# K times V in linear attention: one moving operand of 260 columns and two products in place of three

### What is the reference?

```python
q, k = relu(to_heads(q)), relu(to_heads(k))           # (B, 32, 32, N)
v_pad = jnp.pad(v, ((0, 0), (0, 0), (0, 1), (0, 0)), constant_values=1.0)
vk = jnp.einsum('bhen,bhdn->bhed', v_pad, k)          # K times V, and the sum of K
out = jnp.einsum('bhed,bhdn->bhen', vk, q)
out = out[:, :, :-1] / (out[:, :, -1:] + 1e-15)
```

### What does the change do?

The high and low parts of K and V become one tile with an axis of two. One matmul with K's high part as weights takes the high and low parts of V, 2 x 130 columns, as its moving operand, and writes them side by side in 260 columns of the bank. The product of K's low part with V's high part adds into the first 130 of them. At the first tile of a group the wide product comes first, at the others last. `head_blocks` copies the second 128 columns to SBUF, adds the first 128, and then applies the mask. The column of K's sum is taken from the first half alone, as V's low part there is zero.

```diff
--- before.py
+++ after.py
@@ -117,8 +117,8 @@
         g_var = m.sb("g_var", [P, ST])
         with ExitStack() as kv_only:
             kk = Tools(nc, kv_only, "attk")
-            kv_hi = kk.sb("kv_hi", [P, TT, 258], F32R)
-            kv_lo = kk.sb("kv_lo", [P, TT, 258], F32R)
+            kv = kk.sb("kv", [P, 2, TT, 258], F32R)
+            kv_hi, kv_lo = kv[:, 0], kv[:, 1]
             stage_raw = kk.sb("stage_raw", [P, 2, C])
             stage_pair = kk.sb("stage_pair", [P, 2, 2, C], F32R)
         q_hi = m.sb("q_hi", [P, 2, HALF], F32R)
@@ -140,6 +140,7 @@
         wp_stored, wp_in = m.sem("wp_stored"), [m.sem(f"wp_in{h}") for h in range(2)]
         kv_main, kv_hi_ready, kv_lo_ready = m.sem("kv_main"), m.sem("kv_hi_ready"), m.sem("kv_lo_ready")
         kv_free, vk_done, ones_set = m.sem("kv_free"), m.sem("vk_done"), m.sem("ones_set")
+        kvb_step = m.sem("kvb_step")
         kvb_made, kvb_hi_ready, kvb_lo_ready = m.sem("kvb_made"), m.sem("kvb_hi_ready"), m.sem("kvb_lo_ready")
         q_main, q_hi_ready, q_lo_ready = m.sem("q_main"), m.sem("q_hi_ready"), m.sem("q_lo_ready")
         nd_done, den_set, den_turned, o_done = m.sem("nd_done"), m.sem("den_set"), m.sem("den_turned"), m.sem("o_done")
@@ -438,7 +439,11 @@
                 vk = ps[:, 4 + g % 2, :]
                 dve.wait_ge(kvb_lo_ready, b * 8 + g)
                 dve.wait_ge(vk_done, b * 8 + g + 1)
-                dve.tensor_tensor(kvb[:, 0:P], vk[:, 0:P], mask[:], ALU.mult).then_inc(kvb_made, 1)
+                dve.tensor_copy(kvb[:, 0:P], vk[:, 130:258]).then_inc(kvb_step, 1)
+                dve.wait_ge(kvb_step, (b * 8 + g) * 2 + 1)
+                dve.tensor_tensor(kvb[:, 0:P], vk[:, 0:P], kvb[:, 0:P], ALU.add).then_inc(kvb_step, 1)
+                dve.wait_ge(kvb_step, (b * 8 + g) * 2 + 2)
+                dve.tensor_tensor(kvb[:, 0:P], kvb[:, 0:P], mask[:], ALU.mult).then_inc(kvb_made, 1)
                 dve.tensor_scalar(kvb[:, P:2 * P], mask[:], vk[:, P:P + 1], None, ALU.mult).then_inc(kvb_made, 1)
 
             def head_blocks_low(b, g):
@@ -991,8 +996,12 @@
                             pe.wait_ge(x1_ready, b * 8)
                     if g >= 2:
                         pe.wait_ge(kvb_made, (b * 8 + g - 1) * 2)
-                mm = product3(pe, ps[:, 4 + g % 2, 0:130], kv_hi[:, t, 0:P], kv_lo[:, t, 0:P],
-                              kv_hi[:, t, P:258], kv_lo[:, t, P:258], t == 0, t == TT - 1)
+                both = ps[:, 4 + g % 2, 0:260].rearrange("p (a n) -> p a n", a=2)
+                if t == 0:
+                    pe.matmul(both, kv_hi[:, t, 0:P], kv[:, :, t, P:258], start=True, stop=False)
+                mm = pe.matmul(ps[:, 4 + g % 2, 0:130], kv_lo[:, t, 0:P], kv_hi[:, t, P:258], start=False, stop=False)
+                if t:
+                    mm = pe.matmul(both, kv_hi[:, t, 0:P], kv[:, :, t, P:258], start=False, stop=t == TT - 1)
                 mm.then_inc(vk_done if t == TT - 1 else kv_free, 1)
 
             def query(b, u):
```

### What does the profiler show before the change?

How to read it: one execution, slowest core, us unless ns; L and a number is a source line. 1 busy time by engine, 2 the same in 40 slices (tenths; PEclk the granted TensorE clock), 3 DMA queues, 4 the chain that set the end, 5 groups by cost and what they waited for, 6 DMA issues and landing times. The chain is left out here.

```text
span 3342.7 us, 43509 instructions
## 1 busy us (share of the span) xinstructions
PE 3160.7 (95%) x17408; PEld 2750.3 (82%) x17408; DVE 1887.7 (56%) x2953; ACT 973.8 (29%) x1718; POOL 432.1 (13%) x254
## 2 busy tenths in 40 slices
PE   7999989999899999899995999989998999999998
PEld 6997789987799878899874787868876888778886
DVE  5226553367853578544755875687755886631111
ACT  3222223322233222322113553245512554111110
POOL 3333221200222102112110000100001000010000
PEclk9999999999999999999997999989999999999999
DMA  6766647664476554677536667856685766865552
GB/s 255 279 249 245 207 169 271 237 227 178 158 268 238 207 212 150 226 297 277 202 132 227 224 237 258 312 209 226 243 320 200 257 236 242 302 227 191 198 190 101
DMA packets 222999, 759.08 MB, mean 227 GB/s; under 512 B 18128, under 2 KB 116688, under 8 KB 171216
## 3 DMA queue, kind: packets, MB, share of 16 engines
q1 hardware_dynamic: 146640, 693.36, 56.1%
q10 hardware_dynamic: 70528, 46.15, 4.3%
q0 software_dynamic: 5632, 16.80, 1.3%
HBM read 580.05 MB, written 188.78 MB: 230 GB/s over the span
## 5 line engine op out<-in xcount | busy, mean ns | idle before, releaser
L58 PE MATMUL att_ps<-att_w,att_act_hi 128*128 128x256 f32 x2048 | 596.6, 291 | 0.0
L59 PE MATMUL att_ps<-att_w,att_act_hi 128*128 128x256 f32 x2048 | 582.1, 284 | 0.0
L60 PE MATMUL att_ps<-att_w,att_act_lo 128*128 128x256 f32 x2048 | 582.0, 284 | 0.0
L58 PE MATMUL mix_o_ps<-mix_down_w,mix_h_hi 128*128 128x512 f32 x1024 | 410.7, 401 | 45.5 <-issue 24.3
L58 PE MATMUL att_ps<-att_act_hi,att_w 128*128 128x512 f32 x1024 | 407.9, 398 | 21.3 <-issue 17.6
L58 PE MATMUL mix_hy_ps<-mix_xT_hi,mix_up_w 128*128 128x512 f32 x1024 | 402.4, 393 | 8.3 <-DVE mix_xT_lo L1639 8.3
L59 PE MATMUL mix_o_ps<-mix_down_w,mix_h_hi 128*128 128x512 f32 x1024 | 404.9, 395 | 0.0
L60 PE MATMUL mix_o_ps<-mix_down_w,mix_h_lo 128*128 128x512 f32 x1024 | 404.8, 395 | 0.0
L60 PE MATMUL att_ps<-att_act_hi,att_w 128*128 128x512 f32 x1024 | 403.0, 394 | 0.0
L59 PE MATMUL att_ps<-att_act_lo,att_w 128*128 128x512 f32 x1024 | 402.0, 393 | 0.0
L60 PE MATMUL mix_hy_ps<-mix_xT_hi,mix_up_w 128*128 128x512 f32 x1024 | 399.8, 390 | 0.0
(11 more groups left out here) (198 smaller groups left out, 5035.8 us busy)
## 6 DMA issues: line engine op xcount, KB each, us to landing
mix_up_w<-w_split SPq DMA_DIRECT2D x128, 1024.0 KB, 5.2
mix_down_w<-w_split SPq DMA_DIRECT2D x64, 2048.0 KB, 7.8
att_w<-w_att SPq DMA_DIRECT2D x52, 2048.0 KB, 7.9
w_split<-attk_stage_pair SPq DMA_DIRECT2D x64, 1024.0 KB, 4.8
attk_stage_raw<-w_ffn SPq DMA_DIRECT2D x64, 512.0 KB, 9.0
w_att<-att_w SPq DMA_DIRECT2D x12, 2048.0 KB, 11.8
att_xa<-x SPq DMA_DIRECT2D x32, 512.0 KB, 4.2
both_x<-w_kvqp SPq DMA_DIRECT2D x16, 1024.0 KB, 7.7
```

Source lines behind the costliest of these rows:

```text
L58: pe.matmul(out, w_hi, x_hi, start=start, stop=False)
L59: pe.matmul(out, w_hi, x_lo, start=False, stop=False)
L60: return pe.matmul(out, w_lo, x_hi, start=False, stop=stop)
```

### How long did it take before?

| | before |
|---|---|
| median of 3 runs | 3351.45 us (3342.51 to 3353.43) |
| profiled execution, its own time | 3344.48 us |
| its span | 3342.7 us |
| mean granted TensorE clock | 0.976 |
| PE, matmuls | 3160.7 us busy, 95%, 17408 instructions |
| PEld, weight loads | 2750.3 us busy, 82%, 17408 instructions |
| DVE (VectorE) | 1887.7 us busy, 56%, 2953 instructions |
| ACT (ScalarE) | 973.8 us busy, 29%, 1718 instructions |
| POOL (GpSimd) | 432.1 us busy, 13%, 254 instructions |

### What was expected?

The prediction took TensorE, paced by weight loads, to bound the changed stage. Saving 0.10 us in each of 256 groups, about 26 us, counted from 3351.45 us (three runs of before), gave 3326 us, range 3314 to 3342.

### What happened to the run time?

The edit saved 0.74% of the run time.

| | before | after |
|---|---|---|
| median, 6 runs each | 3343.39 us (3340.92 to 3353.43) | 3321.33 us (3315.78 to 3325.70) |
| ratio, 95% interval | | 0.9926 (0.9912 to 0.9940) |
| profiled execution | 3344.48 us | 3315.78 us |
| its span, mean granted clock | 3342.7 us, 0.976 | 3314.0 us, 0.979 |

The kernel is 0.74% faster. With the runs of before that went beside the experiments, the median of before is 3345.86 us (31 runs), so the gain is 3345.86 - 3321.33 = 24.5 us; by the six runs in the table it is 22.1 us between the medians, and the interval of the ratio allows 20 to 29 us. The prediction said 26 us.

What follows compares the result with a forecast made beforehand.

Steps and rivals of the forecast that it cites:

- TensorE sets the pace in this stage: In the changed stage TensorE was busy 169.58 of 170 us, so time taken off it should come off the end.
- Three products of 130 columns cost 0.33 us, the two new ones 0.23 us: Per K times V group, weight loads set the pace at 130 columns; 0.10 us less, about 26 us over 256 groups.
- The wide moving operand streams at full rate: In the K times V product, 260 columns were taken at the 256-column interval, about 0.122 us.
- The price feared: Moving operand jumping between far regions streams at half rate: 260 columns 0.24 us, group 0.35 us, kernel about 3358 us.
- VectorE's extra 18 us stay off the path: Two more VectorE operations in each of 32 head groups, 18 us in all, fit its over 120 us free in 170.

### Why was the prediction right?

**The main cause.** The kernel became 24.5 us faster because TensorE loads K's high part once instead of twice for each tile of tokens in each group of channels, 256 times in all. A product of 130 columns is paced by the load of the 128-column weights that follow it: loads start 0.11 us apart beside it, against 0.12 us beside 256 columns. Shown directly: adding to the changed kernel one matmul with 128 columns of weights and only two moving columns took the time from 3321.3 to 3345.4 us, that is to the time before (3345.9 us). With only 32 columns of weights in that extra matmul it was 3334.8 us.

**TensorE sets the pace in this stage: right.** In the 170 us looked at it was busy for 169.6 us before and 169.5 us after. So the kernel got back what the 256 groups of products saved: from the first to the last K times V matmul the profile shows 1533.0 us before and 1507.6 us after, 0.099 us a group.

**Three products of 130 columns cost 0.33 us, the two new ones 0.23 us: right.** The intervals between the starts of weight loads while these products stream add up to 0.33 us before and 0.23 us after in the timeline, whose times are rounded to 0.01 us. The mean over the groups is 0.099 us less; 256 times that is 25.4 us, against 26 us forecast and 24.5 us between the medians, whose interval (ratio 0.9912 to 0.9940) holds all three. The forecast of the time itself, 3326 us, was counted from three runs of before with a median of 3351.5 us, where 31 runs have 3345.9 us; 26 us off that would be 3320 us, and 3321.3 us was measured. Widening each of the three old products from 130 to 256 columns cost 6.7 us, where 41 us was the price if columns had set the pace. The granted clock from 50 to 220 us was 1.00, the level of 2.4 GHz, before and after, so the gain there is no matter of the clock.

The Trainium skill, in "TensorE: Matmul & The Clock Gate", section "LDWEIGHTS (loading the stationary operand)", puts a load at its number of columns over 1.2, in ns, which is 107 ns for 128 columns and 27 ns for 32. The trace agrees with the first: loads start 0.11 us apart while few columns stream. The second cannot be read alone in the kernel with the 32-column load, as the 130 columns streaming meanwhile hide it; the load behind it started 0.06 us later. The section "Back-to-back issue gap" of the same page says that the spacing is set by load and matmul together, which these runs bear out. Its sustained figure of about 81 ns for a matmul of 128 columns does not hold for these float32r products: 0.11 us with 130 columns.

**The wide moving operand streams at full rate: right.** The price feared was half rate for two regions of a partition that lie far apart: 0.24 us for the 260 columns, which would have made 3358 us. In the trace the interval between loads while the 260 columns stream is 0.13 us (0.12 us in the mean over the groups), about what 256 columns take, and the kernel took 3321.3 us. With the wide product split into two of 130 columns from the same layout it took 3341.3 us, so the gain goes with the load and not with the layout.

**VectorE's extra 18 us stay off the path: right but for 0.2 us, and with less room than was said.** Its busy time grew by 17.5 us. The prediction held that at the last group of a batch TensorE first has another query product of 24 matmuls to do, 5.5 us in the trace. In the third batch the last operation on the head blocks took 2.48 us in place of 0.28, beside an operation of GpSimd over the same time, and ended at 1116.30 us. The last matmul of the query product had started at 1115.91 us and had 0.23 us to stream, so TensorE waited, 0.2 us by the profile, for the bank that the head blocks are read from. In the kernel before, GpSimd's operation at this place began after both operations on the head blocks had ended, and TensorE did not wait. In the fourth batch VectorE had two other operations of 1.28 us queued ahead of the head blocks, which started at 1551.2 us and ended at 1552.3 us, 0.3 us before TensorE's first product with Q; there it did not wait. No other wait for this work shows.

**What the two profiles alone would have misled about.** Their spans differ by 28.7 us, not 24.5. The last 3 us lie outside the K times V work, in parts that the change does not touch. The mean granted clock over the whole span was 0.976 before and 0.979 after, but that this is their cause is not shown: behind the K times V work it was 0.97 in both. The interval from the runs (20 to 29 us) cannot tell 24.5 from 28.7 us.

### What carries over to other kernels?

Look at the distance between the starts of weight loads, not at the duration of matmuls: where it stays the same for half the columns, the load sets the pace, and products that share their weights should be made one with a wider moving operand, even at the price of more work on an engine with room. Here a product of 130 columns wasted about half of its slot (0.06 us with a load of only 32 columns beside it, 0.11 us with one of 128); at 256 columns there was almost nothing more to gain (0.12 us, against a load of 0.11 us). Count the gain as loads removed times the load's interval, less what the wider product takes beyond it (here 0.11 less 0.01 us), and only for stages in which TensorE has no idle time. A longer chain on VectorE can come to lie beside GpSimd's work and be stretched, as here at one place, so look at the last operations before TensorE needs its result.

### What did the runs show of the hardware?

A matmul of two moving columns costs as much as one of 130 when its weights have 128 columns: 24.0 us for 256 of them, 0.094 us each, and 0.11 us each in the timeline. One with 32 weight columns is not free either: 13.5 us, 0.053 us each. It sits between two loads of 128 columns, and the load that it displaces no longer overlaps the 130 columns before it.

Small operations of VectorE were stretched to 2.4 us and more beside GpSimd. The kernel after, at its first head blocks (start us, duration us, engine, line, operation):

```profile
66.58 4.62 POOL L687 TENSOR_TENSOR att_w<-both_x,att_w 128x2048 fp32r<-128x2048 f32 x1 [4.65 <-ACT att_w L781]
68.26 0.28 DVE L442 COPY att_kvb<-att_ps 128x128 f32<-128x128 f32 x1
68.57 0.29 DVE L444 TENSOR_TENSOR att_kvb<-att_ps,att_kvb 128x128 f32<-128x128 f32 x1
68.90 2.45 DVE L446 TENSOR_TENSOR att_kvb<-att_kvb,att_mask 128x128 f32<-128x128 f32 x1
```

The mask multiplication L446, whose two inputs lie in SBUF, took 2.45 us in seven of the 32 head groups, each time during GpSimd's operation on the attention weights, and ended 0.15 us after it. The copy L442 and the addition L444, which read the bank in PSUM, ran during the same seven and kept to 0.28 and 0.29 us. In the kernel before, seven of the 32 operations of L442 took 2.74 us in the same way. That the two engines share something here is the obvious reading, but no run was made to show it. The one long operation of L447, at 1113.8 us, is the one for which TensorE waited.
